# Projections of the inner attention between the scores and the transposed scores on TensorE

## What was changed

In every step of the inner attention, the call that issues the projection on TensorE stands after the scores for the maxima and before the transposed scores, where it stood after the weighing. The same matmuls run with the same operands and the same semaphores, and the programs of the other engines are as before.

```diff
                     t, u = (it + 1, p - 2) if p >= 2 else (it, p + 6)
                     if ok(t) and (L + t, u) in unit_no:
                         inner_scores(L + t, u)
+                    if p in (4, 5):
+                        if ok(it - 1):
+                            inner_project("o%d" % (p - 4), L + it - 1, range(4), True, True)
+                    elif ok(it + 2):
+                        k = {0: "k", 1: "k", 2: "q", 3: "q", 6: "v", 7: "v"}[p]
+                        inner_project(k, L + it + 2, range(4 * (p % 2), 4 * (p % 2) + 4), p % 2 == 0, p % 2 == 1)
                     t, u = (it, p - 1) if p else (it - 1, 7)
                     if ok(t) and (L + t, u) in unit_no:
                         inner_keyed(L + t, u)
                     t, u = (it, p - 2) if p >= 2 else (it - 1, p + 6)
                     if ok(t) and (L + t, u) in unit_no:
                         inner_weigh(L + t, u)
-                    if p in (4, 5):
-                        if ok(it - 1):
-                            inner_project("o%d" % (p - 4), L + it - 1, range(4), True, True)
-                    elif ok(it + 2):
-                        k = {0: "k", 1: "k", 2: "q", 3: "q", 6: "v", 7: "v"}[p]
-                        inner_project(k, L + it + 2, range(4 * (p % 2), 4 * (p % 2) + 4), p % 2 == 0, p % 2 == 1)
```

## What the kernel has to compute

```python
def _layer(x, wqkv, qs, ksc, wo, ...):              # x: 2048 x 1024 on each core
    q, k, v = split(shift_token(x) @ wqkv, 3)       # 8 heads of 64
    q, k = l2norm(q) * qs, l2norm(k) * ksc          # per head
    q, k = rotary_xpos(q, k)
    sim = 8 * q @ k.T                               # a window of 512 keys back
    sim = where(i < j or i > j + 512, -big, sim)
    o = softmax(sim) @ v
    x = x + o @ wo
    ...                                             # then layer norm and feed-forward
for l in range(2):
    x = _layer(x, wqkv[l], ...)
```

## Baseline

| what | before |
|---|---|
| time, median of 3 runs | 2427.1 us (2425.55 to 2428.19) |
| the profiled execution: its time | 2431.07 us |
| the profiled execution: span of its slowest core (core 1) | 2429.2 us |
| TensorE busy (share of the span) | 2052.5 us (84%) |
| VectorE, GpSimd, ScalarE busy | 963.8, 902.4, 846.5 us |
| mean granted TensorE clock of the core | 0.931 |
| 690 to 960 us (inner attention, layer 0): TensorE, GpSimd busy, of 270 us | 230.63, 194.35 us |
| the same stretch: VectorE, ScalarE busy | 156.07, 137.97 us |
| the same stretch: granted TensorE clock | 0.96 |

### Its profile

The page is one execution under the profiler, slowest core; times in us unless marked ns, Lnnn a source line. Parts: engine busy times, 40 slices in busy tenths (PEclk is TensorE's granted clock), DMA queues, the critical chain, the costliest instruction groups (busy, mean ns, idle before and its releaser), DMA issues.

```text
span 2429.2 us, 38122 instructions; the slowest of 8 cores (2411.9 to 2429.2 us)
## 1 busy us (share of the span) xinstructions
PE 2052.5 (84%) x14544; PEld 988.8 (41%) x14544; DVE 963.8 (40%) x1715; ACT 846.5 (35%) x1313; POOL 902.4 (37%) x1265
## 2 busy tenths in 40 slices
PE   1799999993578888389999999588888299999998
PEld 0345555541234444244444444234444144444443
DVE  0355555552245556422231111245655411333334
ACT  1355555553245554321111110345554321112211
POOL 1556666653577765100100000776675100101100
PEclk9899999996689999689999999789999599999999
DMA  9400000003900000145503441700000235404823
GB/s 189 101 10 19 19 19 19 19 18 72 147 8 8 6 8 2 34 60 81 81 18 52 70 67 32 123 8 8 8 6 1 52 53 82 78 27 87 151 69 104
DMA packets 79021, 122.29 MB, mean 50 GB/s; under 512 B 5932, under 2 KB 55724, under 8 KB 78848
## 3 DMA queue, kind: packets, MB, share of 16 engines
q0 software_dynamic: 62320, 81.22, 21.3%
q1 hardware_dynamic: 16528, 38.64, 5.1%
HBM read 167.50 MB, written 16.78 MB: 76 GB/s over the span
## 4 chain that ended last, share of the span: by engine, by line
PE 64%; POOL 18%; DVE 6%; ACT 4%; DMA 4%; issue 4%; SPq 1%; POOLq 0%; DVEq 0%; ACTq 0%
PE pJ L696 6%; PE pJ L913 6%; PE pX L913 6%; PE pJ L838 5%; PE pJ L897 3%; PE pJ L898 3%; PE pS L897 3%; PE tbf L898 3%; PE pX L898 3%; PE pS L898 3%; PE pX L897 3%; PE tr L897 3%; POOL cols L504 2%; POOL i_t L495 2%; POOL i_t L500 2%
## 5 line engine op out<-in xcount | busy, mean ns | idle before, releaser
L1181 DVE TENSOR_REDUCE cols<-pS 128x2 f32<-128x768 f32 (+2 forms) x232 | 185.8, 801 | 260.3 <-PE pS L767 244.8
L416 POOL DMA_DIRECT2D w1bf<-w1p x44 | 39.7, 902 | 578.0 <-PE tbf L898 504.3
L1019 ACT ACTIVATE i_pt<-pX 128x768 bf16<-128x768 f32 (+2 forms) x232 | 159.3, 687 | 236.2 <-PE pX L793 225.1
L1128 DVE TENSOR_REDUCE cols<-pS 128x2 f32<-128x768 f32 (+2 forms) x128 | 115.1, 899 | 133.4 <-PE pS L629 119.9
L1300 DVE SCALAR_TENSOR_TENSOR geglu<-pX,b1a_sb,gelu 128x512 bf16<-128x512 f32 x88 | 62.0, 746 | 261.2 <-PE pX L898 261.2
L913 PE MATMUL pJ<-w2bf,geglu 128*128 128x512 bf16 x704 | 159.8, 380 | 2.9 <-DVE x_sb L1314 2.9
L913 PE MATMUL pX<-w2bf,geglu 128*128 128x512 bf16 x704 | 159.8, 380 | 0.0
L897 PE MATMUL pJ<-ln2T,w1bf 128*128 128x512 bf16 x352 | 137.8, 392 | 8.0 <-DVE ln2T L1270 4.3
L838 PE MATMUL pJ<-i_wqkv,i_xa 128*128 128x512 bf16 x384 | 113.9, 425 | 33.3 <-DMA i_wo<-wo 31.8
L1081 ACT ACTIVATE gelu<-pS,b1g_sb 128x512 f32<-128x512 f32 (+1 forms) x88 | 55.8, 684 | 243.2 <-PE pS L898 243.2
L898 PE MATMUL pJ<-ln2T,w1bf 128*128 128x512 bf16 x352 | 137.7, 391 | 0.0
(11 more groups left out here) (197 smaller groups left out, 4196.9 us busy)
## 6 DMA issues: line engine op xcount, KB each, us to landing
w1bf<-w1p POOLq DMA_DIRECT2D x40, 1024.0 KB, 9.5
w2bf<-w POOLq DMA_DIRECT2D x2, 5376.0 KB, 51.7
x_scratch<-x_sb SPq DMA_DIRECT2D x16, 512.0 KB, 2.6
x1b<-x_scratch SPq DMA_DIRECT2D x16, 512.0 KB, 4.9
h2B<-x_sb POOLq DMA_DIRECT2D x32, 254.0 KB, 2.6
out<-x_sb SPq DMA_DIRECT2D x15, 512.0 KB, 3.4
i_wqkv<-wqkv POOLq DMA_DIRECT2D x2, 3072.0 KB, 26.2
x_sb<-x SPq DMA_DIRECT2D x1, 4096.0 KB, 61.9
```

The costliest lines, as they stand in the source:

```text
L1019: act.activation(bass.AP(IB[e // NT].pt[n % 3], 0, [[768, 128], [384, 2], [1, w]]), bass.AP(pX, 0, [[1024, 128], [512, 2], [1, w]]), AF.Ex ...
L1128: dve.tensor_reduce(o_mx[t % 2][:, 2 * pr:2 * pr + 2], bass.AP(pS, 0, [[1024, 128], [512, 2], [1, n]]), AX.X, ALU.max)._wait_ge(oP_s, 8 * ...
L1181: dve.tensor_reduce(i_mxp[e % 2][u % 2][:, u // 2 * 2:u // 2 * 2 + 2], bass.AP(pS, 0, [[1024, 128], [512, 2], [1, w]]), AX.X, ALU.max)._wa ...
```

## Measured

Change in run time: +2.3%.

The changed kernel takes 2484.35 us (median of 4 runs; before in the same session 2427.64 us). The ratio is 1.0232, 95% interval 1.0211 to 1.0252: slower by about 57 us.

What follows compares the result with a forecast made beforehand. The prediction took the ends of the two chains behind GpSimd's splits to set the period. About 1.5 us per iteration over 26 iterations gave 39 us, less a few us at low clock: 2462 us, range 2440 to 2482.

Steps and rivals of the forecast that it cites:

- Where the bound lies: Inner attention: TensorE idles twice per iteration for GpSimd's split maxima, 1.64 us before step 4 and 0.45 us before step 0.
- the chain to step 4: Work behind GpSimd's split before step 4, starting with ScalarE's copy of k, which waits for the last projection matmul.
- The copy of k: ScalarE, step 1: the copy follows an exponential that starts later, so it starts near 811.9, not 811.24: 0.65 us later.
- The weighing of step 5: Start of the chain to step 0: the weighing now stands behind the projection, 0.86 us later, and the transposes wait correspondingly.
- a few us: Taken off the 39 us loss for stretches where TensorE's clock is low and it has little idle to begin with.
- 1.5 us: Predicted loss per inner-attention iteration, from the later copy of k and the later weighing of step 5 together.
- the 26 iterations: Two layers, 14 iterations each with k and q to project, 13 of them counted in full.
- The strongest way to the other side: Copy of k 0.67 us earlier, later weighing finds slack: 17 us off, 2410 us; faster by over 0.2% given 0.09.

## Afterwards

### Why the prediction had the direction and missed the size

The main cause of the measured outcome: the change makes two waits of TensorE in each iteration of the inner attention longer, and behind them TensorE's granted clock falls to 0.50, that is 1.2 GHz. One is the wait for GpSimd's split of the maxima at the head of step 4 (from 1.64 to 2.22 us). The other is the wait at step 6 for xb, the input tile that ScalarE casts (from 0.95 to 1.82 us). The counts below are over the 18 iterations with the full window of keys on the slowest core, and the transposes of the split maxima at the head of steps 0 and 4 cut each in two. After, the clock was low somewhere between step 4 and the next step 0 in 18 of 18, before in 7 of 18. With the changed order kept and both waits filled with matmuls whose results nobody uses, the clock stayed at 1.00 and the loss went from 2.32% to 0.43%. So the low clock costs the changed kernel about 46 us in all. The kernel before already lost some 7 us to it, by the estimate further down, so about 40 of the 57 us are low clock that the change added.

- Where the bound lies. The prediction said that TensorE is held twice per iteration by the splits on GpSimd, so that a reordering counts by where it moves the start of the chains behind them. That held for the chain to step 4. It overlooked the wait for xb, which appears in it only in the words that the transposes wait longer. It had found that ScalarE's program holds an exponential ahead of the copy of k, and the same holds for xb: its cast stands behind the exponential of step 5, so it comes no sooner after that step's weighing (2.10 us in both kernels), while the projection that TensorE ran in that time now runs ahead of it.
- The copy of k. The prediction said 0.65 us later per iteration, since ScalarE's program holds an exponential ahead of the copy and that now starts after the projection. Right, with a slightly smaller size: 5.21 us behind the transpose of step 0 against 4.63 us, and step 0 to step 4 takes 11.19 against 10.61 us, 0.58 us more. With the copy put ahead of the exponential in the changed kernel, that interval fell to 9.84 us and the kernel ran at 0.9961 (0.9939 to 0.9984) of the time before.
- The weighing of step 5. The prediction said that it ends 0.86 us later, behind the projection, and delays step 0 by as much. This step failed: with the clock high, step 4 to step 0 takes 11.00 us against 10.89 us, so the cost is 0.11 us. The chain behind the weighing runs over VectorE (L1203, L1204) to the normalizing of q on GpSimd (L504), and it had slack that the prediction did not see, because GpSimd was still busy with the rotation of q (L500). The timeline of VectorE before:

```profile
822.76 1.04 DVE L1204 TENSOR_SCALAR cols<-cols 128x8 f32<-128x8 f32 x1
```

  The timeline of GpSimd before:

```profile
822.50 1.27 POOL L500 TENSOR_TENSOR i_t<-i_t,i_t 128x512 f32<-128x512 f32 x1
823.87 1.65 POOL L504 TENSOR_TENSOR cols<-cols 128x8 f32<-128x8 f32 x1
```

  The changed kernel with both waits filled, so at the high clock (L1213 there is L1204), VectorE and then GpSimd:

```profile
827.29 0.33 DVE L1213 TENSOR_SCALAR cols<-cols 128x8 f32<-128x8 f32 x1
```

```profile
826.32 1.28 POOL L500 TENSOR_TENSOR i_t<-i_t,i_t 128x512 f32<-128x512 f32 x1
827.70 1.65 POOL L504 TENSOR_TENSOR cols<-cols 128x8 f32<-128x8 f32 x1
```

  The changed kernel itself, behind a fall of the clock, VectorE and then GpSimd:

```profile
836.03 0.17 DVE L1204 TENSOR_SCALAR cols<-cols 128x8 f32<-128x8 f32 x1
```

```profile
836.28 1.65 POOL L504 TENSOR_TENSOR cols<-cols 128x8 f32<-128x8 f32 x1 [1.33 <-DVE cols L1204]
```

  Before, GpSimd was in the rotation of q until 823.77 (822.50 + 1.27) and went on to L504 at 823.87. VectorE's tiny L1204 lasted 1.04 us, to 823.80, and hid that GpSimd was the one that held. With both waits filled, the weighing ends 4.37 us after the transpose of step 4 (825.39 less 821.02), against 3.63 us before (820.85 less 817.22), so 0.74 us later; L504 starts 6.68 us after it against 6.65 us. The delay is absorbed there: GpSimd is again in the rotation, until 827.60, and L1204 is shorter and ends with it. In that run the transpose of step 0 waits for nothing (it waited 0.45 us for GpSimd before), so what is left, 0.11 us, would be TensorE's own order behind the later xb; that is read from the trace and not tested. Where the clock was low, L504 does wait for L1204, 1.33 us in the lines above. The GPSIMD Engine Reference of the Trainium skill (section Specifications) says that GpSimd shares its SBUF interfaces with VectorE, and that VectorE instructions contend that are in a 2-port perf mode or have two SBUF inputs. L1204 has one input, and no view shows its mode; the trace agrees in that before, the L1204 of q took 0.17 us with GpSimd idle (7 of the 18 iterations, those with the low clock) and otherwise 1.03 to 1.19 us, ending within 0.04 us of L500. No run here took that contention away on purpose.
- The clock. The prediction took "a few us" off for stretches where the clock is low and TensorE has little idle to begin with. This is the term that was mis-sized, and its sign was wrong: it never asked what longer waits do to the clock. Per full iteration the traces give +0.58 us for the copy, +0.11 us for the later weighing and xb at the high clock, and for the low clock +1.54 us: step 4 to step 0 takes 12.80 us on average after, 1.80 us above the 11.00 us of the high clock, where before it took (7 x 11.55 + 11 x 10.89)/18 us, 0.26 us above its 10.89 us. The sum is 2.23 us, where the prediction had 1.5 us. Over the 26 iterations that the prediction counted for the two layers that is 58 us, of which 15 are the copy, 3 the weighing and xb, and 40 the clock (an estimate: it prices the iterations with a shorter window like full ones); the 0.26 us of the kernel before are its 7 us. With both waits filled, 26 x (0.58 + 0.11 - 0.26) us leaves 11 us, and 0.43% is 10 us. That the forecast of 2462 us came within 22 us of the measured time is luck: 0.86 us for the weighing, which cost 0.11 us, stood in for part of the clock. The page TensorE: Matmul & The Clock Gate of the Trainium skill (section HAM oscillation — how this bites in real kernels) describes a loop in which the waits let the clock fall anew in every pass, so that the price is paid per pass. The trace agrees, 18 of 18 intervals. The page's waits, for transfers, are about 3 to 5 us; here 2.22 and 1.82 us were enough.
- The two halves. With the output projections alone moved the kernel took 1.0134 (1.0091 to 1.0178) of the time before, with k, q and v alone 1.0090 (1.0061 to 1.0119). The first loss is the clock: with the wait for xb filled it went to 0.9989 (0.9972 to 1.0007).
- The strongest way to the other side, in which the copy of k gets out earlier, the later weighing finds slack and the kernel gains 17 us, did not occur. The slack was there, and the earlier copy needed ScalarE's order moved with TensorE's: with that one line the kernel took 0.9961 of the time before, some 9 us less.

What stays open: why the clock falls behind one of the long waits and not behind the other. In the changed kernel it fell behind the wait of step 4 in 17 of 18 intervals and behind that for xb in five; with the output projections alone moved it fell mostly behind the wait for xb (1.82 us); with the copy of k put first that wait was as long, and it fell in 3 of 18 intervals.

### What to carry to other kernels

An instruction stream that is moved on one engine has to be held against the order of the engines that read its results: here the copy of k stood behind an exponential in ScalarE's program, and the earlier projection only made the copy later. Look then for everything else that stands behind the same kind of instruction (here xb). Where TensorE waits a microsecond or two in every pass, price a longer wait not by its length alone but also by the matmuls behind it at half the clock, and count in the trace how often the clock is low already (in 7 of 18 iterations here, before the change). When a short instruction looks long in the chain of waits (1.04 us for 8 columns), look at what the other engine ran at the same time before calling it the link that holds.

### What the runs showed of the hardware

- The same four matmuls took 1.03 us at granted clock 1.00 and 1.91 us at 0.50. In the changed kernel one fall of the clock cost about 1.5 us in an interval that takes 11.00 us at the high clock (12.29 to 12.64 us, 14 intervals), and two cost about 3 us (13.97 to 13.99 us, 4 intervals).
- Matmuls with unused results, added to fill its two longer waits, made the changed kernel faster, by 1.9% of the time before: 2.32% slower without them, 0.43% with them. Filling the wait of step 4 alone left it 1.50% slower, with the low clock behind the wait for xb in 16 of 18 intervals.
- A wait of 1.82 us for xb went with a low clock in 14 of 18 intervals where the wait of step 4 was 1.65 us (the output projections alone moved), and in 3 of 18 where that was 0.88 us (the copy of k put first): the fall depends on more than the length of the wait just before it.
- A VectorE instruction on 8 columns took 0.17 us with GpSimd idle and 1.04 us while GpSimd ran a 512-column sum, ending with it within 0.03 us.
